# Opening of a one-core decoder layer: loads in another order, weights prepared one by one, and products nobody reads among the first transpositions

## The chip, the cores and the metric

The program runs on one core of one Trainium2 chip. The metric is the device time of one execution in microseconds (us), where lower is better. Medians over several executions are compared. The profile records one execution with the hardware profiler; its span runs from the first to the last recorded instruction.

## The reference, cut to what matters

The input `x` has 32 sequences of 128 tokens with 128 features; `ctx_1024` has the same shape. The layer has three parts, each followed by adding the input and a layer norm:

```python
x = _layernorm(x + _L0_attn_ref(x, W_in, conv_w, conv_b, dt_bias, A_log, D, norm_scale, W_out))  # state space mixer
x = _layernorm(x + _L0_xattn_ref(x, ctx_1024, ctx_1024, wq, wk, wv, wo))                         # 16-head causal attention
x = _layernorm(x + _L0_ffn_ref(x, router_w, gate_w, up_w, down_w))                               # 8 experts, top 2
```

Only the first part is touched by the change. In it `zxbcdt = u @ W_in` gives three things: a gate `z`, the channels `xBC` and two step sizes `dt` per token. A causal convolution of four taps with bias `conv_b` and a SiLU run over `xBC`; `dt` goes through `softplus(dt + dt_bias)` and is multiplied by `-exp(A_log)`; then follow a decaying sum over earlier tokens, a skip with `D`, the gate, a root-mean-square norm with `norm_scale`, and `@ W_out`.

## The kernel before

**Stages.** The first part takes the 32 sequences in 16 pairs, the attention does the same, and the experts take 71 tiles of 128 tokens. Each engine has its own program, written out by hand, and the programs meet in semaphores. Nothing is scheduled: an engine does its instructions in the order of the code, and a wait holds everything behind it on that engine.

**The opening** is what the change touches. It is all that comes before the loop over pairs, and has these streams:

- SyncE (`block.sync`, L396) issues the loads on one queue: x groups 0 and 1 (four sequences each, 256 KB, L398), `w_in` (128x642, 321 KB, L399), the convolution weights `cw` (128x1536, 768 KB, L400), the bias `cb` (128x384, 192 KB, L402), `w_out`, `nscale`, and three loads of 1 KB each, `a_log`, `dt_bias` and `d_skip` (L403 to L407). Then come x groups 2 to 7 (L409), the attention weights (L411) and the router weight (L412). Behind them stand nine stores `slots<-pad_rows` of up to 2145 KB that clear the experts' rows (L416); they wait for constants of GpSimd.
- GpSimd (L538) writes constants, first `ident` and `ident_bf` (identities in float32 and bfloat16), and later the `ua` tiles (L602), which need `dt`.
- TensorE (L683) turns each x group with four transpositions into one PSUM bank (L691), and forms the `dt` products of the group before it: four products of 128x128 with 128x2 in `dt_products` (L679), recorded as eight because float32 takes two passes. After the eight groups it turns the attention and router weights (L701, L705). Then it waits for all 24 steps of weight preparation and runs the front of pair 0: `front_bc` (L742, L745), `front_z` (L754), and `front_x` twice (L761, L764). The loop body follows with `seg` (L776 to L780), the front of the next pair piece by piece, and `yy` (L790).
- ScalarE (L1047) loads a function table and evicts each turned group to `xT` (L1051). After that it makes `xh`, the rounded half of the first two pairs (`hi`, L1058), three steps on `dt` (L1065 to L1069), a second table load (L1070), the five weight evictions (L1126, L1128), and `tanh_bc`, `z_copy`, `tanh_x` and `xdt_step` for pair 0.
- VectorE (L1303) waits for all small loads, prepares the weights in 24 steps (`prep`, L1306, each waiting for the one before it), then makes `xl`, the remainder of `xh` (`lo`, L1340), then `dt_v` (L1347) and the rest of the `dt` chain, then `gate_bc`, `gate_x` and `w_step` for pair 0.

**What pair 0 waits for.** `seg(0,0)` needs `gate_bc` (VectorE, behind `tanh_bc`) and `ua` (GpSimd, behind the `dt` chain). `yy(0,0)` needs `w_sb`, which goes through `e_step` (L1098), `w_step` (L1380) and GpSimd's `skip_step` (L607).

## Time and profile before

| what | us |
|---|---|
| median of 3 runs | 713.2 |
| lowest and highest run | 707.08, 713.41 |
| the profiled execution | 711.92 |
| its span | 710.2 |
| TensorE busy in the span | 635.9 (90%) |

The profiled execution took 1.72 us more than its span, and is 1.28 us below the median of the runs. A row of the chain view says what the end of the program waited for, in order of time: start, length, and the engine or transfer. A row of the timeline has start, length, engine, line, operation, and in brackets the idle time before it and what ended that. The granted clock in the windows view is a share of full speed: 1.00 is 2.4 GHz and 0.50 is 1.2 GHz.

### The profile page before, as it was taken

Reading aid. Unit: us, or ns where it says so; the run is one execution under the profiler, and the core shown is the slowest. Engines: PE = TensorE matmul, PEld = TensorE weight load, DVE = VectorE, ACT = ScalarE, POOL = GpSimd, SP = SyncE. Lnnn points to the kernel's source line nnn. Section 1 sums busy time; section 2 is a strip of 40 time slices with the busy share of each in tenths; the row PEclk is TensorE's granted clock in tenths of the full one; section 3 lists DMA queues with packets and bytes.
Section 4 is the critical chain, followed back from the end, with each engine's and each line's share of the span. In section 5 each row is a group of like instructions: output and inputs, shape, how many; then the busy total and the mean of one; then the engine's idle time right before and its main releaser. Section 6 shows DMA issues by size and latency. Waiting matters only on the chain.

```text
span 710.2 us, 21473 instructions
## 1 busy us (share of the span) xinstructions
PE 635.9 (90%) x6952; PEld 573.3 (81%) x6999; DVE 429.2 (60%) x1542; ACT 338.8 (48%) x897; POOL 275.9 (39%) x442
## 2 busy tenths in 40 slices
PE   4999999999687999999999997649999999999953
PEld 4999999998466787777777775549999999999942
DVE  3557777776744778777878875514444444444436
ACT  2355555555153656665665654423333333333317
POOL 8157666665100322233332234503343434334420
PEclk9999999999698999999999999979999999999977
DMA  7999997000686564555654530946666767676545
GB/s 215 194 190 179 179 183 129 0 0 17 156 200 137 133 158 131 152 141 156 158 151 127 136 95 29 292 143 217 225 222 223 248 224 238 226 240 226 189 164 207
DMA packets 136973, 117.67 MB, mean 166 GB/s; under 512 B 44397, under 2 KB 107637, under 8 KB 136933
## 3 DMA queue, kind: packets, MB, share of 16 engines
q1 hardware_dynamic: 131524, 107.97, 59.3%
q0 software_dynamic: 4320, 8.92, 4.3%
q8 instruction: 23, 0.38, 0.2%
q10 hardware_dynamic: 1088, 0.26, 0.2%
q14 instruction: 18, 0.14, 0.1%
HBM read 39.99 MB, written 37.50 MB: 109 GB/s over the span
## 4 chain that ended last, share of the span: by engine, by line
PE 75%; DVE 7%; DMA 7%; SPq 5%; issue 3%; ACT 2%; POOL 0%; DVEq 0%; ACTq 0%; POOLq 0%
PE bank L1025 17%; PE bank L1034 9%; PE bank L764 6%; PE bank L849 4%; PE bank L745 3%; PE bank L872 3%; PE bank L869 3%; PE bank L885 3%; PE bank L846 2%; PE bank L889 2%; PE bank L790 2%; PE bank L801 2%; PE bank L728 2%; SPq L481 2%; DMA stack<-scr 2%
## 5 line engine op out<-in xcount | busy, mean ns | idle before, releaser
L1025 PE MATMUL bank<-xeT,w_now 128*128 128x128 f32 x1136 | 140.4, 277 | 0.0
L1025 PEld LDWEIGHTS bank<-xeT,w_now 128*128 128x128 f32 x1136 | 134.4, 194 | 0.0
L1472 DVE TENSOR_REDUCE mx<-bank 128x4 f32<-128x512 f32 x128 | 86.5, 686 | 48.4 <-PE bank L849 47.1
L1635 DVE TENSOR_TENSOR hid<-sg,bank 128x512 f32<-128x512 f32 x71 | 48.9, 688 | 96.7 <-PE bank L1025 78.3
L335 POOL TENSOR_TENSOR spare_pool<-minus_half 1x1 f32<-1x1 f32 x87 | 15.9, 183 | 222.8 <-DVE y_out L1642 109.7
L1183 ACT ACTIVATE pT<-bank 128x512 f32<-128x512 f32 x128 | 72.4, 592 | 43.3 <-PE bank L872 43.1
L671 POOL DMA_INDIRECT parts<-y_out,part_i x71 | 69.8, 983 | 31.4 <-issue 30.1
L1034 PE MATMUL bank<-w_all,hid 128*128 x568 | 76.6, 278 | 1.9 <-issue 0.9
L1034 PEld LDWEIGHTS bank<-w_all,hid 128*128 128x128 f32 x568 | 69.0, 192 | 4.1 <-issue 3.8
L652 POOL DMA_INDIRECT slots<-row,slot_i x64 | 62.7, 980 | 19.5 <-issue 19.2
L1270 ACT ACTIVATE xeT<-bank 128x128 f32<-128x128 f32 x71 | 19.7, 278 | 104.0 <-PE bank L1006 104.0
L849 PE MATMUL bank<-stack 72*128 72x128 bf16 x512 | 52.1, 226 | 7.7 <-DMA stack<-scr 3.5
L1277 ACT ACTIVATE sg<-bank 128x512 f32<-128x512 f32 x71 | 42.4, 597 | 31.4 <-PE bank L1025 31.4
L849 PEld LDWEIGHTS bank<-stack 72*128 72x128 bf16 x512 | 41.4, 101 | 18.6 <-issue 2.8
L872 PEld LDWEIGHTS bank<-stack 74*128 74x128 bf16 x512 | 39.7, 97 | 15.8 <-issue 0.5
L872 PE MATMUL bank<-stack 74*128 74x128 bf16 x512 | 49.8, 219 | 0.2 <-issue 0.2
L869 PE MATMUL bank<-mask_k,ident_bf 128*128 128x512 bf16 x126 | 48.3, 383 | 0.5 <-DMA stack<-nm_T 0.5
L602 POOL TENSOR_TENSOR ua<-upto,dt_parts 128x512 fp32r<-128x512 f32 x32 | 34.0, 1063 | 14.7 <-DVE dt_parts L1360 14.7
L846 PE MATMUL bank<-mask_q,ident_bf 128*128 128x512 bf16 x84 | 33.9, 404 | 6.4 <-DMA stack<-scr 6.2
L764 PE MATMUL bank<-wconv_h,xh 128*128 128x256 f32 x128 | 38.7, 302 | 0.0
L764 PE MATMUL bank<-wconv_h,xl 128*128 128x256 f32 x128 | 36.0, 281 | 0.0
L764 PE MATMUL bank<-wconv_l,xh 128*128 128x256 f32 x128 | 36.0, 281 | 0.0
(254 smaller groups left out, 1484.5 us busy)
## 6 DMA issues: line engine op xcount, KB each, us to landing
w_now<-w_all SPq DMA_DIRECT2D x71, 512.0 KB
stack<-scr SPq DMA_DIRECT2D x192, 96.0 KB
slots<-pad_rows SPq DMA_DIRECT2D x8, 2145.0 KB, 31.1
xs_in<-slots SPq DMA_DIRECT2D x71, 65.0 KB
y_in<-parts SPq DMA_DIRECT2D x16, 256.0 KB, 5.2
scr<-qk_part SPq DMA_DIRECT2D x16, 192.0 KB, 2.3
scr<-qk_part SPq DMA_DIRECT2D x32, 96.0 KB, 2.4
x_nat<-in_x_dram SPq DMA_DIRECT2D x8, 256.0 KB, 6.0
```

The lines of the kernel that those rows point to most:

```text
L652: nc.gpsimd.indirect_dma_start(out=slots, out_offset=bass.IndirectOffsetOnAxis(ap=slot_i[p][:, 2 * j + k:2 * j + k + 1], axis=0), in_=row[ ...
L671: nc.gpsimd.indirect_dma_start(out=parts, out_offset=bass.IndirectOffsetOnAxis(ap=part_i[q][:, 0:1], axis=0), in_=y_out[q][:, :], in_offse ...
L764: last = pe.matmul(o, xx[p][:, j, k:k + S], wt[:, k, 0:DI], start=False, stop=(k == TAPS - 1 and wt is wconv_l))
L846: pe.matmul(b[:, :], ident_bf[:, :], mask_q[:, :, :], start=True, stop=False)
L849: last = pe.matmul(b[:, q * P:(q + 1) * P], stack[p][0][0:KROWS, j, h, :], stack[p][1][0:KROWS, j, h, :], start=False, stop=(q == HG - 1))
L869: pe.matmul(b[:, :], ident_bf[:, :], mask_k[:, :, :], start=True, stop=False)
L872: last = pe.matmul(b[:, q * P:(q + 1) * P], stack[p][1][:, j, h, :], stack[p][0][:, j, h, :], start=False, stop=(q == HG - 1))
L1025: last = pe.matmul(b[:, c * P:(c + 1) * P], w_now[q][:, k, c * P:(c + 1) * P], xeT[q][:, :], start=True, stop=True)
L1034: last = pe.matmul(bank[4][:, 0:D], hid[q % 2][:, c * P:(c + 1) * P], mine[:, 0, c * P:(c + 1) * P], start=(c == 0), stop=(c == FC - 1))
L1183: nc.scalar.activation(pT[j][:, g, :], bank[4 + g % 2][:, :], ACT.Exp, scale=HD ** -0.5).then_inc(p_r, 1)
L1472: nc.vector.tensor_reduce(mx[j][:, HG * g:HG * g + HG], bank[2 + g % 2][:, :].rearrange("p (h k) -> p h k", h=HG), AX_X, ALU.max).then_inc ...
L1635: nc.vector.tensor_tensor(hid[q % 2][:, :], sg[q % 2][:, :], bank[2][:, :], ALU.mult).then_inc(m_hid, 1)
```

## The change

It edits the opening only; the loops are left as they are.

1. SyncE's order of loads becomes x group 0, `w_in`, `cb`, x groups 1 and 2, `cw`, x groups 3 to 7. The five small loads move to ScalarE's queue, between its first table load and its first eviction. `cb` and `cw` get semaphores of their own.
2. GpSimd makes `ident_bf` first and `ident` second. TensorE waits for these two alone, and no longer for `after_f`, `upto` and `future`.
3. A new function `keep_busy` writes products of `ident_bf` with itself repeated four times (128x512 in bfloat16) into bank 7, which nothing reads before it is overwritten: eight at the start, one ahead of groups 1, 2, 4, 5, 6 and 7, and six ahead of group 3, 20 in all.
4. VectorE no longer waits for all small loads at its start. It prepares `w_in`'s part once `w_in` is there, then the bias, then the convolution weights: 15 steps (`PREP_FRONT`), for which TensorE now waits in place of 24. Behind them come `lo` for the first two pairs, then the remaining five steps that `seg` needs (`after` and four memsets), then `dt_v`, and last the four steps on `w_out` and `d_diag`.

```diff
@@ -36,6 +36,7 @@
 POOLN = 5 * 2 + 2 + 4 + 4 + 4 + 4 + 2
 POOL1 = 18
 PREP = 24
+PREP_FRONT = 15
 C2N = 9
 C3N = 10
 RT = 15
@@ -258,7 +259,7 @@
         s_w = sem("weights_loaded")
-        s_win = sem("w_in_loaded")
+        s_win, s_cb, s_cw = sem("w_in_loaded"), sem("conv_bias_loaded"), sem("conv_weights_loaded")
         s_xl = f_ld = [sem(f"x_or_parts_loaded{g}") for g in range(NB // 4)]
         s_pool = sem("pool_consts")
         s_prep = sem("dve_prep")
@@ -394,19 +395,17 @@
         @block.sync
         def _(sp):
-            for g in range(2):
+            def load_x(g):
                 sp.dma_start(x_nat[:, 4 * g:4 * g + 4, :], x_rows[:, 4 * g:4 * g + 4, :]).then_inc(s_xl[g], 16)
+            load_x(0)
             sp.dma_start(w_in[:, :], t["L0_attn_W_in"]).then_inc(s_win, 16)
+            sp.dma_start(cb[:, :], t["L0_attn_conv_b"][None, :].to_broadcast([P, CC])).then_inc(s_cb, 16)
+            load_x(1)
+            load_x(2)
             sp.dma_start(cw[:, :, :].rearrange("p k c -> p (k c)"),
-                         t["L0_attn_conv_w"].rearrange("k a c -> a (k c)").to_broadcast([P, TAPS * CC])).then_inc(s_w, 16)
-            sp.dma_start(cb[:, :], t["L0_attn_conv_b"][None, :].to_broadcast([P, CC])).then_inc(s_w, 16)
-            sp.dma_start(w_out[:, :, :], t["L0_attn_W_out"].rearrange("(h p) e -> p h e", p=P)).then_inc(s_w, 16)
-            with nc.allow_non_contiguous_dma(reason="256 scales, once"):
-                sp.dma_start(nscale[:, :], t["L0_attn_norm_scale"].rearrange("(h p) -> p h", p=P)).then_inc(s_w, 16)
-            for dst, name in ((a_log, "A_log"), (dt_bias, "dt_bias"), (d_skip, "D")):
-                sp.dma_start(dst[:, :], t["L0_attn_" + name][None, :].to_broadcast([P, NH])).then_inc(s_w, 16)
-            for g in range(2, NB // 4):
-                sp.dma_start(x_nat[:, 4 * g:4 * g + 4, :], x_rows[:, 4 * g:4 * g + 4, :]).then_inc(s_xl[g], 16)
+                         t["L0_attn_conv_w"].rearrange("k a c -> a (k c)").to_broadcast([P, TAPS * CC])).then_inc(s_cw, 16)
+            for g in range(3, NB // 4):
+                load_x(g)
             for k in ("wq", "wk", "wv", "wo"):
                 sp.dma_start(wx_nat[k][:, :], t["L0_xattn_" + k]).then_inc(s_wx, 16)
             sp.dma_start(rw_nat[:, :], t["L0_ffn_router_w"]).then_inc(rw_ld, 16)
@@ -550,8 +549,8 @@
                     nc.gpsimd.affine_select(out=tile, in_=tile, compare_op=op, fill=fill, base=base,
                                             pattern=pattern, channel_multiplier=cm).then_inc(s_pool, 1)
                 written[0] += 1
+            const(ident_bf[:, :], [(ALU.not_equal, 0, [[-1, P]], 1, 1.0)], 0.0)
             const(ident[:, :], [(ALU.not_equal, 0, [[-1, P]], 1, 1.0)], 0.0)
-            const(ident_bf[:, :], [(ALU.not_equal, 0, [[-1, P]], 1, 1.0)], 0.0)
             const(after_f[:, :], [(ALU.is_gt, 0, [[-1, P]], 1, 0.0)], 1.0)
             const(upto[:, :, :], [(ALU.is_ge, 0, [[0, 2 * NH], [1, P]], -1, 0.0)], 1.0)
             const(future[:, :, :], [(ALU.is_gt, 0, [[0, NH], [-1, P]], 1, 0.0)], NEG)
@@ -682,8 +681,15 @@
         @block.tensor
         def _(pe):
-            pe.wait_ge(s_pool, 10)
+            def keep_busy(number):
+
+                for _ in range(number):
+                    pe.matmul(bank[7][:, :], ident_bf[:, :], ident_bf[:, None, :].to_broadcast([P, 4, P]), start=True, stop=True)
+            pe.wait_ge(s_pool, 2)
+            keep_busy(8)
+            pe.wait_ge(s_pool, 4)
             for g in range(NB // 4):
+                keep_busy({0: 0, 3: 6}.get(g, 1))
                 pe.wait_ge(s_xl[g], 16)
                 if g >= 2:
                     pe.wait_ge(s_xT, g - 1)
@@ -705,7 +711,7 @@
             pe.transpose(bank[5][:, 0:NE], rw_nat[:, :], ident[0:NE, 0:NE]).then_inc(s_wT, 1)
-            pe.wait_ge(s_prep, PREP)
+            pe.wait_ge(s_prep, PREP_FRONT)
             pe.wait_ge(s_pool, POOL1)
             def front_tr(n, p, k):
@@ -1046,11 +1052,16 @@
         @block.scalar
         def _(act):
             nc.scalar.preload_act_table_set("natural_log_exp_and_others")
+            for dst, name in ((a_log, "A_log"), (dt_bias, "dt_bias"), (d_skip, "D")):
+                act.dma_start(dst[:, :], t["L0_attn_" + name][None, :].to_broadcast([P, NH])).then_inc(s_w, 16)
+            act.dma_start(w_out[:, :, :], t["L0_attn_W_out"].rearrange("(h p) e -> p h e", p=P)).then_inc(s_w, 16)
+            with nc.allow_non_contiguous_dma(reason="256 scales, once"):
+                act.dma_start(nscale[:, :], t["L0_attn_norm_scale"].rearrange("(h p) -> p h", p=P)).then_inc(s_w, 16)
             for g in range(NB // 4):
                 act.wait_ge(s_xtr, g + 1)
                 nc.scalar.activation(xT[:, 4 * g:4 * g + 4, :], bank[g % 2][:, :].rearrange("p (b s) -> p b s", b=4),
                                      ACT.Copy).then_inc(s_xT, 1)
-            act.wait_ge(s_w, 16 * 7)
+            act.wait_ge(s_w, 16 * 5)
             nc.scalar.activation(a_neg[:, :], a_log[:, :], ACT.Exp)
             def hi(n, p):
                 if not isinstance(n, int) or n >= 2:
@@ -1309,43 +1320,45 @@
                 ins.then_inc(s_prep, 1)
                 dve.wait_ge(s_prep, made[0])
-            dve.wait_ge(s_w, 16 * 7)
             dve.wait_ge(s_win, 16)
-            dve.wait_ge(s_pool, 10)
             prep(nc.vector.tensor_copy(wz_h[:, :], w_in[:, 0:DI]))
             prep(nc.vector.tensor_tensor(wz_l[:, :], w_in[:, 0:DI], wz_h[:, :].bitcast(F32), ALU.subtract))
-            for k in range(TAPS):
-                prep(nc.vector.tensor_tensor(wconv[:, k, :], cw[:, k, :], w_in[:, ZX:ZX + CC], ALU.mult))
+            dve.wait_ge(s_cb, 16)
             prep(nc.vector.tensor_copy(cb_part[0][:, :], cb[:, :]))
-            prep(nc.vector.tensor_copy(wconv_h[:, :, :], wconv[:, :, :]))
-            prep(nc.vector.tensor_tensor(wconv_l[:, :, :], wconv[:, :, :], wconv_h[:, :, :].bitcast(F32), ALU.subtract))
-
             prep(nc.vector.tensor_tensor(cb_rest[:, :], cb[:, :], cb_part[0][:, :], ALU.subtract))
             prep(nc.vector.tensor_copy(cb_part[1][:, :], cb_rest[:, :]))
             prep(nc.vector.tensor_tensor(cb_part[2][:, :], cb_rest[:, :], cb_part[1][:, :], ALU.subtract))
+            dve.wait_ge(s_pool, 10)
             prep(nc.vector.tensor_scalar(cb_rows[:, :], cb_part[0][:, :], ident[:, 0:1], None, ALU.mult))
             for i in (1, 2):
                 prep(nc.vector.scalar_tensor_tensor(out=cb_rows[:, :], in0=cb_part[i][:, :], scalar=ident[:, i:i + 1],
                                                     in1=cb_rows[:, :], op0=ALU.mult, op1=ALU.add))
+            dve.wait_ge(s_cw, 16)
+            for k in range(TAPS):
+                prep(nc.vector.tensor_tensor(wconv[:, k, :], cw[:, k, :], w_in[:, ZX:ZX + CC], ALU.mult))
+            prep(nc.vector.tensor_copy(wconv_h[:, :, :], wconv[:, :, :]))
+            prep(nc.vector.tensor_tensor(wconv_l[:, :, :], wconv[:, :, :], wconv_h[:, :, :].bitcast(F32), ALU.subtract))
+            assert made[0] == PREP_FRONT, made[0]
+            def lo(n, p):
+                dve.wait_ge(split_hi, n + 1)
+                nc.vector.tensor_tensor(xl[p][:, :, TAPS - 1:TAPS - 1 + S], xT[:, bass.ds(n * 2, 2), :],
+                                        xh[p][:, :, TAPS - 1:TAPS - 1 + S].bitcast(F32), ALU.subtract).then_inc(split_lo, 1)
+
+            dve.wait_ge(s_pool, POOL1)
+            lo(0, 0)
+            lo(1, 1)
             prep(nc.vector.tensor_copy(after[:, :], after_f[:, :]))
             for p in range(2):
                 prep(nc.vector.memset(b_sb[p][NS:P, :], 0.0))
                 prep(nc.vector.memset(c_sb[p][NS:P, :], 0.0))
+            dve.wait_ge(s_dtps, NB // 4)
+            dve.wait_ge(s_w, 16 * 5)
+            nc.vector.tensor_tensor(dt_v[:, :, :], bank[6][:, 0:NB * NH].rearrange("p (b h) -> p b h", h=NH),
+                                    dt_bias[:, None, :].to_broadcast([P, NB, NH]), ALU.add).then_inc(s_dt, 1)
             for h in range(NH):
                 prep(nc.vector.tensor_scalar(w_out[:, h, :], w_out[:, h, :], nscale[:, h:h + 1], None, ALU.mult))
                 prep(nc.vector.tensor_scalar(d_diag[:, h, :], ident[:, :], d_skip[:, h:h + 1], None, ALU.mult))
             assert made[0] == PREP, made[0]
-            def lo(n, p):
-                dve.wait_ge(split_hi, n + 1)
-                nc.vector.tensor_tensor(xl[p][:, :, TAPS - 1:TAPS - 1 + S], xT[:, bass.ds(n * 2, 2), :],
-                                        xh[p][:, :, TAPS - 1:TAPS - 1 + S].bitcast(F32), ALU.subtract).then_inc(split_lo, 1)
-
-            dve.wait_ge(s_pool, POOL1)
-            lo(0, 0)
-            lo(1, 1)
-            dve.wait_ge(s_dtps, NB // 4)
-            nc.vector.tensor_tensor(dt_v[:, :, :], bank[6][:, 0:NB * NH].rearrange("p (b h) -> p b h", h=NH),
-                                    dt_bias[:, None, :].to_broadcast([P, NB, NH]), ALU.add).then_inc(s_dt, 1)
             dve.wait_ge(s_dtx, 3)
             nc.vector.scalar_tensor_tensor(out=dt_v[:, :, :], in0=dt_v[:, :, :], scalar=0.0, in1=dt_e[:, :, :],
                                            op0=ALU.max, op1=ALU.add).then_inc(s_dt, 1)
```

On TensorE, the start of the program up to x group 3, before the change (`bank<-ident,x_nat` are transpositions, `bank<-w_in,xT` the `dt` products):

```order
2 L691 MATMUL bank<-ident,x_nat 128x128 x8
3 L679 MATMUL bank<-w_in,xT 128x2 x4
4 L691 MATMUL bank<-ident,x_nat 128x128 x4
5 L679 MATMUL bank<-w_in,xT 128x2 x4
6 L691 MATMUL bank<-ident,x_nat 128x128 x4
```

and the same place after it (`bank<-ident_bf` are the products nobody reads):

```order
2 L687 MATMUL bank<-ident_bf 128x512 x8
3 L697 MATMUL bank<-ident,x_nat 128x128 x4
4 L687 MATMUL bank<-ident_bf 128x512
5 L697 MATMUL bank<-ident,x_nat 128x128 x4
6 L678 MATMUL bank<-w_in,xT 128x2 x4
7 L687 MATMUL bank<-ident_bf 128x512
8 L697 MATMUL bank<-ident,x_nat 128x128 x4
9 L678 MATMUL bank<-w_in,xT 128x2 x4
10 L687 MATMUL bank<-ident_bf 128x512 x6
11 L697 MATMUL bank<-ident,x_nat 128x128 x4
```

The order of the real work is the same; 16 of the 20 added products stand ahead of x group 3.

On VectorE, from the last large weight step to the end of the `dt` chain, before the change (`xl` is `lo`, `dt_v<-bank` opens the `dt` chain):

```order
11 L1328 SCALAR_TENSOR_TENSOR cb_rows<-cb_part,ident,cb_rows 128x384 x2
12 L1330 CAST after<-after_f 128x128
13 L1332 MEMSET b_sb 64x256
14 L1333 MEMSET c_sb 64x256
15 L1332 MEMSET b_sb 64x256
16 L1333 MEMSET c_sb 64x256
17 L1335 TENSOR_SCALAR w_out<-w_out,nscale 128x128
18 L1336 TENSOR_SCALAR d_diag<-ident,d_skip 128x128
19 L1335 TENSOR_SCALAR w_out<-w_out,nscale 128x128
20 L1336 TENSOR_SCALAR d_diag<-ident,d_skip 128x128
21 L1340 TENSOR_TENSOR xl<-xT,xh 128x2x128 x2
22 L1347 TENSOR_TENSOR dt_v<-bank,dt_bias 128x64
```

and after it:

```order
11 L1340 TENSOR_TENSOR wconv_l<-wconv,wconv_h 128x1536
12 L1344 TENSOR_TENSOR xl<-xT,xh 128x2x128 x2
13 L1350 CAST after<-after_f 128x128
14 L1352 MEMSET b_sb 64x256
15 L1353 MEMSET c_sb 64x256
16 L1352 MEMSET b_sb 64x256
17 L1353 MEMSET c_sb 64x256
18 L1356 TENSOR_TENSOR dt_v<-bank,dt_bias 128x64
19 L1359 TENSOR_SCALAR w_out<-w_out,nscale 128x128
20 L1360 TENSOR_SCALAR d_diag<-ident,d_skip 128x128
21 L1359 TENSOR_SCALAR w_out<-w_out,nscale 128x128
22 L1360 TENSOR_SCALAR d_diag<-ident,d_skip 128x128
```

The pair of `xl` moved ahead of the five small steps, so these now stand between `xl` and `dt_v`; the four steps on `w_out` and `d_diag` moved behind `dt_v`.

On SyncE, the loads of the opening before the change:

```order
2 L398 DMA x_nat<-in_x_dram 128x4x128 x2
3 L399 DMA w_in<-in_L_attn_W_in_dram 128x642
4 L400 DMA cw<-in_L_attn_conv_w_dram 128x1536
5 L402 DMA cb<-in_L_attn_conv_b_dram 128x384
6 L403 DMA w_out<-in_L_attn_W_out_dram 128x2x128
7 L405 DMA nscale<-in_L_attn_norm_scale_dram 128x2x1
8 L407 DMA a_log<-in_L_attn_A_log_dram 128x2
9 L407 DMA dt_bias<-in_L_attn_dt_bias_dram 128x2
10 L407 DMA d_skip<-in_L_attn_D_dram 128x2
11 L409 DMA x_nat<-in_x_dram 128x4x128 x6
```

and after it:

```order
2 L399 DMA x_nat<-in_x_dram 128x4x128
3 L401 DMA w_in<-in_L_attn_W_in_dram 128x642
4 L402 DMA cb<-in_L_attn_conv_b_dram 128x384
5 L399 DMA x_nat<-in_x_dram 128x4x128 x2
6 L405 DMA cw<-in_L_attn_conv_w_dram 128x1536
7 L399 DMA x_nat<-in_x_dram 128x4x128 x5
```

Five loads left this queue, and x groups 1 and 2 now stand ahead of `cw`, x group 3 right behind it.

## Rows read from the trace of the kernel before

**Rows 1.** Chain that ended last, in order of time: start us, length us, what.
```profile
6.90 5.97 DMA x_nat<-in_x_dram
...
15.53 0.95 PE bank L691 x4
...
26.30 3.20 PE bank L679 x16
...
30.66 0.33 PE bank L742
30.98 2.56 PE bank L745 x12
...
37.70 0.22 PE bank L776 x2
...
41.09 0.51 PE bank L790 x4
...
47.29 1.43 PE bank L745 x12
```

**Rows 2.** Windows view; PE is the third column, the granted clock the third last.
```profile
30.60:34.10 3.50, 3.50 (x18) 3.50 (x18) 1.02 (x6) 2.55 (x8) 2.04 (x2) 1.00 1.27 176
34.10:37.60 3.50, 3.50 (x31) 3.41 (x30) 1.22 (x3) 1.52 (x4) 0.00 (x0) 1.00 1.27 201
...
447.00:448.00 1.00, 0.53 (x3) 0.19 (x3) 0.00 (x0) 0.56 (x2) 0.83 (x2) 0.90 0.79 241
```

**Rows 3.** Timeline of TensorE, transpositions of two experts' weights.
```profile
444.10 2.80 PE L982 MATMUL bank<-ident,w_nat 128*128 128x128 f32 x12
...
449.01 1.53 PE L982 MATMUL bank<-ident,w_nat 128*128 128x128 f32 x12 [0.52 <-DMA w_nat<-in_L_ffn_down_w_dram]
```

**Rows 4.** Timeline of GpSimd, second identity of the opening.
```profile
1.91 0.29 POOL L550 TENSOR_SCALAR_AFFINE_SELECT ident_bf<-ident_bf 128x128 bf16<-128x128 bf16 x1
```

**Rows 5.** x loads: x group 0 (issued at 0.78 us), then groups 6 and 7.
```profile
DMA to landing us min/median/max: 2.8/2.8/2.8
...
L409 SPq DMA_DIRECT2D x_nat<-in_x_dram x2: 727/1280/1834, 10.1 to 12.0; - x2
...
DMA to landing us min/median/max: 5.2/5.8/6.3
```

**Rows 6.** A load issued from ScalarE's queue, later in the program: ns minimum, median, maximum.
```profile
L1205 ACTq DMA_DIRECT2D stack<-nm_T x32: 621/624/1266, 190.5 to 430.2; - x32
```

**Rows 7.** Timeline of VectorE, ScalarE and GpSimd: weight steps, dt chain, pair 0.
```profile
12.95 2.33 DVE L1318 TENSOR_TENSOR wconv<-cw,w_in 128x384 f32<-128x384 f32 x4
...
18.14 1.76 DVE L1321 TENSOR_TENSOR wconv_l<-wconv,wconv_h 128x1536 fp32r<-128x1536 f32 x1
...
23.17 0.23 DVE L1330 CAST after<-after_f 128x128 fp32r<-128x128 f32 x1
...
24.97 0.28 DVE L1335 TENSOR_SCALAR w_out<-w_out,nscale 128x128 f32<-128x128 f32 x1
...
27.46 0.77 DVE L1340 TENSOR_TENSOR xl<-xT,xh 128x256 fp32r<-128x256 f32 x2 [1.24 <-ACT xh L1058]
...
29.54 0.22 DVE L1347 TENSOR_TENSOR dt_v<-bank,dt_bias 128x64 f32<-128x64 f32 x1 [1.31 <-PE bank L679]
...
32.59 0.21 ACT L1128 ACTIVATE rw_T<-bank 128x8 f32<-128x8 f32 x1
...
33.64 0.39 ACT L1074 ACTIVATE t_bc<-bank 128x256 f32<-128x256 f32 x1 [0.85 <-PE bank L745]
...
34.63 0.60 ACT L1080 ACTIVATE z_sb<-bank 128x512 f32<-128x512 f32 x1 [0.60 <-PE bank L754]
...
37.06 0.70 ACT L1091 ACTIVATE xdt<-x_s,dt_half 128x128 f32<-128x128 f32 x2 [0.49 <-DVE x_s L1374]
37.73 0.38 ACT L1084 ACTIVATE t_x<-bank 128x256 f32<-128x256 f32 x1
...
40.10 0.73 POOL L607 TENSOR_TENSOR w_sb<-w_sb,d_diag 128x256 f32<-128x256 f32 x1 [6.23 <-DVE w_sb L1380]
```

More of the change, by code:

```diff
@@ L1329, in _ @@
                                                     in1=cb_rows[:, :], op0=ALU.mult, op1=ALU.add))
-            prep(nc.vector.tensor_copy(after[:, :], after_f[:, :]))
-            for p in range(2):
-                prep(nc.vector.memset(b_sb[p][NS:P, :], 0.0))
-                prep(nc.vector.memset(c_sb[p][NS:P, :], 0.0))
-            for h in range(NH):
-                prep(nc.vector.tensor_scalar(w_out[:, h, :], w_out[:, h, :], nscale[:, h:h + 1], None, ALU.mult))
-                prep(nc.vector.tensor_scalar(d_diag[:, h, :], ident[:, :], d_skip[:, h:h + 1], None, ALU.mult))
-            assert made[0] == PREP, made[0]
+            dve.wait_ge(s_cw, 16)
[4 more added lines that the diff above has]
+            assert made[0] == PREP_FRONT, made[0]
             def lo(n, p):
@@ L1345, in _ @@
             lo(1, 1)
+            prep(nc.vector.tensor_copy(after[:, :], after_f[:, :]))
+            for p in range(2):
+                prep(nc.vector.memset(b_sb[p][NS:P, :], 0.0))
+                prep(nc.vector.memset(c_sb[p][NS:P, :], 0.0))
             dve.wait_ge(s_dtps, NB // 4)
+            dve.wait_ge(s_w, 16 * 5)
             nc.vector.tensor_tensor(dt_v[:, :, :], bank[6][:, 0:NB * NH].rearrange("p (b h) -> p b h", h=NH),
                                     dt_bias[:, None, :].to_broadcast([P, NB, NH]), ALU.add).then_inc(s_dt, 1)
+            for h in range(NH):
+                prep(nc.vector.tensor_scalar(w_out[:, h, :], w_out[:, h, :], nscale[:, h:h + 1], None, ALU.mult))
+                prep(nc.vector.tensor_scalar(d_diag[:, h, :], ident[:, :], d_skip[:, h:h + 1], None, ALU.mult))
+            assert made[0] == PREP, made[0]
             dve.wait_ge(s_dtx, 3)
```

## The prediction

> **What bounds the kernel now.** I read first the chain of waits in order of time, then the granted clock by stretches, then the timeline of the opening engine by engine. From 12.9 us on, the chain is TensorE without a gap: transpositions, `dt` products, weights, the front of pair 0, and the loop [rows 1]. Ahead of it stands a wait of 5.97 us for x group 2, which lands at 12.87 us. So every microsecond taken from TensorE's opening is one from the end, as long as nothing else becomes late.
>
> The opening runs at the lower level of TensorE's clock, 1.2 GHz. The same 12 products of `front_bc` end in 2.56 us for pair 0 and in 1.43 us later [rows 1]; two stretches of 3.50 us on either side of 34.1 us hold 18 and 31 records [rows 2]. The granted clock reads 1.00 in both, so for the opening the pace is the evidence, not that column. The clock rose after the wide products of the front had run without a gap from 30.66 us; the transpositions and two-column products ahead of them, also without a gap, had not raised it. Later, where the column does move (0.90 in the window at 447 us, a mixture of 0.50 and 1.00), 12 transpositions take 2.80 us before the rise and the next 12 take 1.53 us [rows 2, 3]. There the rise came after transpositions with nothing narrow between them.
>
> **Clock and products.** `ident_bf` was ready at 2.20 us [rows 4]; made first, it is ready at about 1.5 us (one identity less, some 0.7 us). A product of 512 columns costs at the lower level twice 2.56/12, that is 0.43 us, and at the upper level twice 1.43/12, 0.24 us. Eight from 1.6 us end at 5.0 us. x group 0 lands at 0.78 + 2.8 = 3.6 us [rows 5], so its transpositions (0.95 us) and the ninth wide product follow at once. I take it that this dense run raises the clock by about 7 us, and that the products ahead of each group keep it there.
>
> At the lower level a group costs (26.30 - 0.95 - 15.53)/4 = 2.46 us [rows 1]. By 1.53/2.80 it becomes 1.35 us, of which 0.52 us are transpositions and 0.83 us `dt` products; with its wide product it is 1.59 us. No row shows these two-column products at the upper level. They may not follow the clock at all (3.20/16 us each, 1.60 us a group): four groups then cost 3.1 us more. I take the scaled value, because the transpositions of rows 3 load the same 128x128 float32 weights.
>
> **Loads.** x groups 6 and 7 land at 16.4 and 17.2 us [rows 5], so from group 2 on a load of 256 KB lands every (17.2 - 12.87)/5 = 0.87 us. TensorE reaches group 3 at about 10.8 us: 6.4 us at the end of the ninth product, two groups with a product between them, then six products. Group 3's x must be there too. At the earliest it lands at the pace of 0.87 us per 256 KB from group 0 on, 2.05 MB later, at 10.6 us. At the latest it lands as it does now, 12.87 + 0.87 = 13.7 us, if the small loads cost the same from another queue. Nearest is the row of x group 2 at 12.87 us: group 3 has one x load more ahead of it, and `w_out` and four tiny loads less in its queue. I take 12.0 us. The other x loads come faster than TensorE then needs them (0.87 against 1.59 us).
>
> On this the Trainium skill, "DMA: Bandwidth & Descriptors", section "Issuing engines are not separate DMA queues", says that loads from any engine run on the same DMA engines, and that another issuer saves only issue time. By that sentence group 3 would land at the late end and the result would be 704.0 us.
>
> ScalarE pays for the issues: five at 0.62 us, at worst 1.27 us each [rows 6], keep it until about 5 us, at worst about 8.4 us. The first eviction is needed by `dt` products that TensorE reaches at about 7 us. At the median the issues cost nothing; at the worst these products come 2 us later, of which the wait for group 3 hides 1.2 us. I take the median. The steps on the convolution weights (2.33 us, 1.76 us [rows 7], and an estimate of 1 us for the cast between them) end by 18 us if `cw` lands just ahead of x group 3; `lo` comes at 20 us, so they are covered, and so is the change from 24 to 15 steps.
>
> **The sum on TensorE.** From 12.0 us: group 3 takes 1.35 us, groups 4 to 6 take 3 x 1.59, then one product and the last transpositions 0.24 + 0.52, to 18.9 us (26.30 now). Two groups of `dt` products and the weights (1.16 us now, 0.64 us then) lead to 21.2 us, where the front starts now at 30.66. The front takes 37.70 - 30.66 = 7.04 us, half of it at the lower level; at the upper it is 1.5 us shorter. `seg` would start at 26.7 us in place of 37.70, and `yy` 3.39 us later, at 30.1 in place of 41.09. That is 11.0 us.
>
> **What is late next.** The change puts `after` and the four memsets between `lo` and `dt_v`; before, they were done long ahead. From the last transposition to the end of `lo` it takes 28.23 - 26.30 = 1.93 us, and the five steps 24.97 - 23.17 = 1.80 us [rows 1, 7]. So `dt_v` starts at 18.9 + 3.73 = 22.6 us, 2.1 us after its products are ready. Behind it on ScalarE stand the `dt` steps, the second table load and five evictions, 32.80 - 29.54 = 3.26 us, to 25.9 us. Only then come `tanh_bc` 0.39, `z_copy` 0.60, `tanh_x` 0.38, the gate 0.49 and `xdt` 0.70, and from the second `tanh_x` to the end of `skip_step` 40.83 - 37.73 = 3.10 us [rows 7]. That ends at 31.5 us, and `yy` waits for it: 1.4 us of the 11.0 are given back. `ua` and `gate_bc`, on which `seg` waits, are late by about half a microsecond, inside this. The gain is 41.09 - 31.5 = 9.6 us. Made against the profiled execution it gives 711.92 - 9.6 = **702.3 us** (the span of 710.2 us and the 1.72 us around it shrink and stay), 1.4% below it and 1.5% below the median of the runs. With group 3 started at 10.8 or 13.7 us it is 701.1 or 704.0 us; with `dt` products that don't follow the clock, 705.4 us.
>
> **The rivals.**
>
> *The clock rises and falls again.* TensorE may idle ahead of x group 3, and the two-column products are most of a group. If it falls at group 3, the rest costs 2.46 us a group and 0.43 us a product: the last transposition ends at 24.5 us, the front starts at 28.9 us, `yy` at 39.3 us, a gain of 1.8 us, 710.1 us. A fall half way gives 706 us. For it: in rows 2 and 3 only stretches without narrow products show a rise. Against it: the products stand in every group.
>
> *The clock does not rise before the front: slower.* Then the 20 products are a pure cost on TensorE at 0.43 us, 8.6 us, against the time that it now idles for loads. Eight products, then group 0, two groups with a product each and six products end at 14.3 us, later than x group 3; then 2.46 + 4 x 2.89 us, 1.6 us of `dt` products and 1.16 us put the front at 31.1 us, 0.4 us later than now: 712.4 us. It decides if TensorE's pace in the first group after the eight products is 0.95 us for four transpositions and stays so.
>
> The Trainium skill, "TensorE: Matmul & The Clock Gate", section "Part 4: PE-mode transpose", says that the full clock does not engage for transpositions. By that rule this rival would hold, at 712.4 us. The trace does not agree at 447 us, where a dozen take 1.53 us [rows 3], so I give it little.
>
> *The gain is lost later*, in a wait at the start of attention or the experts: about 712 us. Nothing after the opening is timed from the start, but the low-clock stretches there can move.
>
> **How the numbers follow.** The forecast has 0.66 (701 to 705.4 us), the falling clock 0.20 (704 to 710), no rise 0.10, a loss later 0.04. Executions of the kernel before differ by 6.3 us, so I widen the forecast's own ends by about 3 us. The range is 697.5 to 710.2 us: it takes in the falling clock and leaves out the last two cases. A measurement of this kernel can tell about 1% from no change, so below 704.8 us is faster: nine tenths of the forecast and a quarter of the falling clock, 0.64. Slower by over 1% would take 719 us, which no case gives: 0.02. The rest, 0.34, is within 1%.
>
> **What would show it.** In the changed kernel: four transpositions of an x group in about 0.5 us from group 1 or 2 on; a wait for x group 3 until about 12 us; the last transposition at 18.9 us and the front's start near 21 us, with 12 products in 1.43 us at once; `dt_v` starting about 2 us after its products, and `yy` of pair 0 waiting for `skip_step` by over 1 us, near 31.5 us. Groups at 2.5 to 2.9 us behind group 3 would prove the falling clock; a first `yy` near 41 us would prove me wrong.

## The result and the profile of the changed kernel

The changed kernel takes 708.23 us (median of 20 runs, 701.98 to 721.51) and the kernel before 711.25 us (20 runs, 707.08 to 716.38). The ratio is 0.9945, with a 95% interval of 0.9922 to 0.9969: 0.55% faster, where 1.4 to 1.5% was forecast. Seven of the changed kernel's 20 runs, each over 1.5% above its fastest, are left out of this ratio, as such runs are of the later ones, but not of the medians (whose own ratio is 0.9958), and what lengthened them is not known. The profiled execution took 706.67 us, with a span of 704.9 us (710.2 before).

The chain in order of time (start us, length us, what) shows the new opening. It answers to [rows 1].

```profile
2.33 7.70 DMA x_nat<-in_x_dram
...
10.07 1.11 PE bank L697 x4
11.18 1.50 PE bank L678 x8
...
15.48 2.58 PE bank L687 x6
...
18.91 0.90 PE bank L678 x8
...
20.05 0.44 PE bank L697 x4
20.49 0.79 PE bank L678 x8
...
24.44 0.45 PE bank L697 x4
...
26.04 0.76 DVE xl L1344 x2
26.80 0.15 DVE after L1350
...
28.51 0.24 DVE dt_v L1356
...
29.62 1.28 ACT L1081
...
36.36 0.74 POOL w_sb L606
...
37.14 0.71 PE bank L796 x4
```

L697 transposes, L678 is the `dt` products, L687 the wide products, L796 the first `yy`. Three things are to be seen. The chain begins with a wait for an x load again, now group 1, which lands at 10.03 us. Four transpositions and eight `dt` products take 1.11 + 1.50 us at 10.07 us but 0.44 + 0.79 us from 20.05 us on. From 24.9 us on the chain is no longer TensorE, as it was before: it runs through `after` and the memsets to `dt_v`, then through ScalarE and GpSimd to the first `yy`. That `yy` starts at 37.14 us in place of 41.09 [rows 1], 3.95 us earlier, and 0.55% of 711.25 us is 3.9 us. The spans of the two profiles differ by more, 5.3 us; the 1.35 us that the opening does not explain came behind it, where two profiles of one kernel below differ by 3.9 us. So the gain is made in the opening, and no loss behind it is seen.

The timeline of TensorE shows where it idled (in brackets the idle time ahead and what ended it):

```profile
1.56 3.60 PE L687 MATMUL bank<-ident_bf 128*128 128x512 bf16 x8 [1.56 <-POOL ident_bf L549]
4.95 0.82 PE L697 MATMUL bank<-ident,x_nat 128*128 128x128 f32 x4
7.31 0.39 PE L687 MATMUL bank<-ident_bf 128*128 128x512 bf16 x1 [1.55 <-DMA w_in<-in_L_attn_W_in_dram]
10.07 1.11 PE L697 MATMUL bank<-ident,x_nat 128*128 128x128 f32 x4 [2.37 <-DMA x_nat<-in_x_dram]
```

And windows of the same kernel (the third last column is the granted clock, the last two the busy share of the DMA engines and GB/s):

```profile
4.50:5.00 0.50, 0.50 (x3) 0.17 (x2) 0.00 (x0) 0.00 (x0) 0.41 (x1) 1.00 0.07 11
5.00:8.50 3.50, 1.15 (x6) 0.62 (x5) 0.72 (x2) 0.60 (x1) 2.81 (x12) 1.00 0.89 278
8.50:9.00 0.50, 0.00 (x0) 0.00 (x0) 0.14 (x1) 0.00 (x0) 0.48 (x1) 0.79 1.09 336
9.00:18.50 9.50, 8.43 (x35) 6.66 (x36) 9.08 (x13) 1.19 (x2) 8.51 (x17) 0.50 0.86 253
18.50:19.00 0.50, 0.50 (x5) 0.50 (x4) 0.50 (x1) 0.05 (x1) 0.00 (x0) 0.50 0.00 0
19.00:24.00 5.00, 5.00 (x46) 4.78 (x47) 0.74 (x1) 2.29 (x4) 0.00 (x0) 1.00 1.11 235
```

The pace shows that the clock had reached its upper level by the ninth product (0.39 us alone; at the lower level such a record reads 0.59). The column of the granted clock can't show a first rise: in these openings it reads 1.00 up to the first fall, at either pace. TensorE then waited 1.55 us for `w_in` and 2.37 us for x group 1. In the second wait, at about 8.8 us, the clock fell to 1.2 GHz and stayed there until 19.0 us, although from 10.07 us on TensorE had no gap. The first row shows a second thing: from 4.5 to 5.0 us the DMA engines are all but idle, although `w_in`, `cb` and two x loads have been issued by 3.35 us; in the kernel before the same half microsecond reads a share of 0.81. That kernel has a dip of its own just ahead of it, 0.23 from 4.0 to 4.5 us, so the fuller comparison is that from 2.5 to 3.0 us: a share of 0.40 here and of 1.09 there.

### The profile page after: what moved, and what is told of

It reads as the page before. It is cut to its first block, busy times and chain, and to the rows that moved or that the text cites. A ratio compares the mean times of both kernels' runs of the same rounds, so it can differ in the third digit from the quotient of the medians.

```text
span 704.9 us, 21516 instructions
## 1 busy us (share of the span) xinstructions
PE 636.0 (90%) x6972; PEld 568.8 (81%) x7019; DVE 429.4 (61%) x1542; ACT 337.8 (48%) x897; POOL 276.8 (39%) x442
## 4 chain that ended last, share of the span: by engine, by line
PE 72%; DVE 8%; DMA 7%; SPq 6%; issue 4%; ACT 3%; POOL 0%; DVEq 0%; ACTq 0%; POOLq 0%
PE bank L1031 18%; PE bank L1040 9%; PE bank L770 6%; PE bank L855 3%; PE bank L751 3%; PE bank L891 3%; PE bank L875 3%; PE bank L878 3%; PE bank L895 2%; SPq L480 2%; PE bank L796 2%; PE bank L852 2%; PE bank L807 2%; SPq L449 2%; PE bank L734 1%
```

## The experiments

My theory after this trace: the wide products do raise the clock, and what spoils the change is the idle time at `w_in` and x group 1, in which it falls. The rivals: the fall was a matter of one execution; the products are worth nothing at all; the loss is on VectorE (`dt_v`) and not on TensorE. Each expectation names its own theories. No kernel leaves out any of the computation; the wide products write a bank that nobody reads.

**The changed kernel once more.** `e12_after_again` is the changed kernel without an edit.

> The changed kernel itself, a second profile. Theory A: TensorE idles over 1 us for w_in and again for x group 1, the clock falls there, and groups behind run at 2.3 to 2.8 us until the clock rises again, at a place that may differ from 19 us; ratio 0.992 to 0.997. Rival (the fall was a matter of that one execution): groups of 1.5 us from the first on, first yy near 33 us.

707.65 us (12 runs), before 709.75 (17 runs), ratio 0.9942 [0.9903, 0.9981]. TensorE's timeline and a window:

```profile
7.66 0.39 PE L687 MATMUL bank<-ident_bf 128*128 128x512 bf16 x1 [1.65 <-DMA w_in<-in_L_attn_W_in_dram]
10.61 1.12 PE L697 MATMUL bank<-ident,x_nat 128*128 128x128 f32 x4 [2.56 <-DMA x_nat<-in_x_dram]
...
37.77 0.71 PE L796 MATMUL bank<-w_sb,xdt 128*128 128x128 f32 x4 [0.46 <-POOL w_sb L606]
```

```profile
9.50:19.50 10.00, 8.89 (x37) 7.12 (x38) 9.58 (x13) 1.20 (x2) 8.25 (x16) 0.50 0.77 228
```

The same waits, the same fall, the same ten microseconds at the lower level. It was not one execution.

**The wait filled.** `e5_fill_wait`, and the same kernel again as `e10_fill_again` on another chip:

```diff
-                keep_busy({0: 0, 3: 6}.get(g, 1))
+                keep_busy({0: 0, 1: 10, 3: 6}.get(g, 1))
 ...
                 if g == 0:
+                    keep_busy(8)
                     pe.wait_ge(s_win, 16)
```

> The changed kernel with 18 more products nobody reads where TensorE waits for w_in and for x group 1 (8 ahead of the wait for w_in, 10 ahead of group 1). My theory now: the clock rises at about 5 us and falls because TensorE waits there; with the wait filled it stays at the upper level, groups take 1.5 us from x group 1 (10 us) on, the last transposition ends at 20 to 21 us in place of 24.9, the first yy starts at 32.5 to 33.5 us in place of 37.1, and it does so in nearly every execution; median about 4 us below the changed kernel's. Rival: the clock falls anyway between the groups, whose products of two columns outweigh the one wide product; then the last transposition ends at 25 us or later, no gain.

> The kernel with the wait for w_in and x group 1 filled (18 wide products), once more, on the chip of the changed kernel's own runs. Theory A: ratio against the kernel before 0.980 to 0.988, and at least 0.006 below the changed kernel in the same call; x groups of 1.25 us and the first yy at 33 us. Rival (the first timing was a lucky stretch): within 0.004 of the changed kernel.

701.68 us (7 runs) against 712.42 (11 runs), ratio 0.9826 [0.9801, 0.9852]; and 700.54 us (6 runs) against 709.75, ratio 0.9873 [0.9828, 0.9919], beside 0.9942 for the changed kernel in that call. TensorE in `e10_fill_again`, and a window:

```profile
5.81 4.37 PE L687 MATMUL bank<-ident_bf 128*128 128x512 bf16 x18
10.01 0.61 PE L697 MATMUL bank<-ident,x_nat 128*128 128x128 f32 x4
10.46 0.95 PE L678 MATMUL bank<-w_in,xT 128*128 128x2 f32 x8
...
32.75 0.71 PE L797 MATMUL bank<-w_sb,xdt 128*128 128x128 f32 x4 [0.49 <-POOL w_sb L606]
```

```profile
9.50:19.50 10.00, 10.00 (x85) 8.67 (x82) 9.62 (x12) 3.43 (x6) 7.99 (x16) 1.00 0.83 237
```

Both windows of 9.50 to 19.50 us hold a busy TensorE; this one is at 1.00 and holds 85 records, that of the changed kernel 37 at 0.50. Group 1 starts as in the changed kernel's first profile (10.01 against 10.07 us), so what was bought is the clock, and the first `yy` comes at 32.75 us, 4.4 us before the changed kernel's 37.14. That settles the main question: the two waits as the change left them, through the clock, cost it more than half of what it could give. One thing it does not settle: the fill takes away idle time and adds wide products at once, and no run tells the two apart. It also does more than hold a clock that is up: the four transpositions of group 0 took 1.06 us in both profiles of this kernel, against 0.61 us for group 1, so the clock rose only while the fill was running.

**The small loads behind the x loads.** `e1_small_last`: the five loads leave ScalarE's queue and are issued by SyncE after x group 7.

```diff
             for g in range(3, NB // 4):
                 load_x(g)
+            for dst, name in ((a_log, "A_log"), (dt_bias, "dt_bias"), (d_skip, "D")):
+                sp.dma_start(dst[:, :], ...).then_inc(s_w, 16)
+            ...
-            for dst, name in ((a_log, "A_log"), (dt_bias, "dt_bias"), (d_skip, "D")):
-                act.dma_start(dst[:, :], ...).then_inc(s_w, 16)
-            ...
```

> The changed kernel with one thing different: the five small loads are issued by SyncE behind x group 7, and ScalarE issues none. In the changed kernel x group 1 lands at 10.03 us and w_in at 7.3 us, the clock rises at about 5.3 us and falls at about 8.8 us while TensorE waits. Theory A (the small loads from ScalarE's queue hold back the large ones): w_in lands by 6 us, x group 1 by 7.5 us, the clock doesn't fall, or falls only at the wait for group 3; the last transposition ends at 19 to 21 us in place of 24.9, and the first yy starts at 31.5 to 33.5 us in place of 37.1; about 4 us faster than the changed kernel. Theory B (w_in and cb stand ahead of x group 1, and their bytes hold it back): x group 1 still lands at 9 to 10 us, the clock falls as before, first yy at about 37 us, no gain.

711.49 us (12 runs) against 711.54 (34 runs), ratio 0.9981 [0.9945, 1.0017]: no gain. The row of the first reader of `w_in` on VectorE, first in the changed kernel, then here (min/median/max ns, first and last start us):

```profile
L1324 DVE CAST wz_h<-w_in x1: 294/294/294, 7.3 to 7.3; 128x256 fp32r<-128x256 f32 x1
```

```profile
L1324 DVE CAST wz_h<-w_in x1: 294/294/294, 4.5 to 4.5; 128x256 fp32r<-128x256 f32 x1
```

TensorE's timeline here, and windows:

```profile
8.21 1.12 PE L702 MATMUL bank<-ident,x_nat 128*128 128x128 f32 x4 [2.78 <-DMA x_nat<-in_x_dram]
...
13.48 2.72 PE L692 MATMUL bank<-ident_bf 128*128 128x512 bf16 x6
```

```profile
4.50:5.00 0.50, 0.50 (x6) 0.42 (x5) 0.47 (x2) 0.00 (x0) 0.44 (x1) 1.00 0.68 130
...
8.00:26.00 18.00, 17.79 (x79) 15.43 (x79) 8.98 (x12) 3.49 (x6) 8.98 (x19) 0.50 0.90 211
26.00:34.00 8.00, 8.00 (x38) 7.45 (x39) 3.88 (x16) 3.16 (x9) 0.00 (x0) 0.50 1.26 182
```

The loads did come earlier, `w_in` by 2.9 us and x group 1 by 1.8 us (8.21 against 10.03), and the hole at 4.5 us is gone (share 0.68). But one wait is left, 2.78 us for x group 1, and the clock fell in it. This time neither the six products at 13.48 us (2.72 us, lower level) nor the single ones raised it again: it was low until 35.0 us, and the first `yy` came at 42.36 us. Theory A was right on the loads, though x group 1 was expected by 7.5 us, and wrong on the clock and the gain: the earlier loads were worth nothing while the clock fell all the same. The profiled execution, at 714.43 us, is the longest of the twelve (the shortest took 704.0), so the clock need not have stayed low as long in the others.

**The small loads on ScalarE's queue alone.** `e4_before_small_act`: the kernel before with only that move.

> The kernel before with one part of the change alone: the five small loads issued by ScalarE. Theory A: the loads issued at the same time by SyncE slow down; x group 1 lands at 7 us or later in place of 4.4 us and w_in at 8 us or later in place of 6.5 us, while x group 2 comes earlier than 12.9 us, by about 1 to 2 us, so the first yy moves by about as much. Theory B: x groups 0 and 1 and w_in land as in the kernel before (3.6, 4.4, 6.5 us), and x group 2 lands at about 10 us, 2 to 3 us earlier.

712.06 us (12 runs), ratio 1.0004 [0.9971, 1.0037]. x group 1 lands at 7.8 us (4.4 before) and `w_in` at 8.8 us (6.54 before); the hole is here too:

```profile
4.50:5.00 0.50, 0.00 (x0) 0.00 (x0) 0.00 (x0) 0.00 (x0) 0.41 (x1) 1.00 0.10 19
```

So the hole and the late loads go with the five issues from ScalarE, with or without the rest of the change. Here they cost no time, since x group 2 lands at 12.6 us as before (12.87) and TensorE waits for it anyway.

**No wide products.** `e2_no_wide`: `keep_busy` issues none.

> The changed kernel without the 20 products nobody reads. If these products are what the change is worth, the whole opening runs at the lower level: groups of 2.46 us from x group 1 at 10.0 us on, the last transposition ends at about 26 us, the front starts at about 30 us with 12 products in 2.56 us, first yy at about 40 us, within 1 us of the kernel before (41.1 us). If the loads alone bring the gain, the first yy is at about 37 us as in the changed kernel.

709.65 us (12 runs), ratio 0.9971 [0.994, 1.0001]. The opening runs at 2.45 us a group throughout; x group 1 is waited for 3.97 us; the first `yy` starts at 39.91 us on the chain. Counted on the chain, the other parts of the change give 1.2 us of the first `yy`, the 20 products as placed 2.8 us more, 18 further ones 4.4 us more.

**VectorE's small steps ahead of `lo`.** `e3_prep_ahead` moves `after` and the four memsets there in the changed kernel, `e7_fill_prep_ahead` and `e11_prep_again` in the filled one:

```diff
+            prep(nc.vector.tensor_copy(after[:, :], after_f[:, :]))
+            for p in range(2):
+                prep(nc.vector.memset(b_sb[p][NS:P, :], 0.0))
+                prep(nc.vector.memset(c_sb[p][NS:P, :], 0.0))
             def lo(n, p):
```

> The changed kernel with the cast of after and the four memsets ahead of lo again, where VectorE waits 6.3 us for ScalarE. My theory: dt_v starts 1.7 us earlier, at about 26.8 us in place of 28.5, the wait of TensorE for skip_step ahead of the first yy goes, and the first yy starts at 36.0 us in place of 37.1, bound by TensorE's own front; the execution is about 1.1 us faster. Rival: another wait on ScalarE (its second table load behind the dt steps) keeps the first yy above 36.8 us.

> The filled wait together with the cast of after and the four memsets ahead of lo. Each alone should add: with the clock held, dt_v starts 1.7 us earlier than with the filled wait alone, TensorE's own front bounds the first yy at 31 to 32 us, 1.1 to 1.5 us earlier. Rival: the chain behind dt_v on ScalarE still ends later than TensorE's front, then 0.5 us or less.

> The same with the cast of after and the four memsets ahead of lo on VectorE. Theory A: the first yy about 1.2 us earlier than in the kernel with the fill alone at equal landing of x group 1, with no wait for skip_step; ratio 0.0015 lower, inside the interval. Rival (the late dt_v costs nothing, another wait takes its place): first yy within 0.3 us of it.

`e3_prep_ahead`: 708.94 us (11 runs), ratio 0.9907 [0.9866, 0.9948], not told apart from the changed kernel; in its profile `dt_v` did start 1.5 us earlier, at 26.99 us, but the clock fell a second time at about 26.1 us and the first `yy` came at 38.98 us (36.0 expected), so that profile says nothing on what the steps are worth. The filled kernels can be compared, since in their profiles the clock did not fall in the opening. `e11_prep_again`:

```profile
10.55 0.60 PE L697 MATMUL bank<-ident,x_nat 128*128 128x128 f32 x4
...
32.07 0.68 PE L797 MATMUL bank<-w_sb,xdt 128*128 128x128 f32 x4
```

From group 1 to the first `yy` it takes 32.07 - 10.55 = 21.52 us, without a wait for `w_sb`; without this edit 32.75 - 10.01 = 22.74 us. The late `dt_v` costs about 1.2 us (the first pair of kernels gives 22.71 and 21.55, the same). The timings cannot show so little: 700.47 us (6 runs), ratio 0.9852 [0.9816, 0.9887], and 700.99 us (6 runs), 0.9865 [0.9827, 0.9902], beside 0.9826 and 0.9873.

**More products, and x group 1 second.** `e6_fill_two` has the fill, two products ahead of each group in place of one, and two ahead of the last `dt` products. `e8_x1_second` loads x group 1 second and the small loads last, with the steps of VectorE moved and `{0: 0, 1: 1, 2: 5, 3: 12}` as table. `e9_x1_fill` is that with eight products ahead of the wait for `w_in` and `{0: 0, 2: 6, 3: 6}`, else 1.

> As the kernel before in this list, with two wide products in place of one ahead of groups 2 and 4 to 7, and two ahead of the last dt products. If one product a group holds the clock, this costs about 1.6 us at the upper level (7 products of 0.22 us) on TensorE and the same or a little more at the first yy. If the clock falls between groups with one product, this version keeps it, and the last transposition ends near 21.5 us where the other's ends at 25 us or later.

> All that the study points to: x group 1 second in SyncE's queue, the five small loads behind x group 7 on SyncE's queue, products that fill the waits for groups 2 and 3 (5 and 12) and two ahead of each later group and the last dt products, and the steps of after and the memsets ahead of lo. Expected: x group 1 lands by 5 us, w_in by 6 us, the clock rises by 5 us and holds; group 3 starts at 11.5 to 13 us, the last transposition ends at 19 to 20.5 us, first yy at 30 to 32 us, about 697 to 699 us where the changed kernel has about 706. Rival: x group 2 or 3 lands later than 14 us behind cw, then the first yy is at 33 us or later and the gain over the version with the filled wait is nothing.

> The changed kernel with x group 1 loaded second, the five small loads issued by SyncE behind x group 7, the small steps on VectorE ahead of lo, and eight wide products ahead of the wait for w_in. Theory A (dense products raise the clock, and it holds as long as TensorE waits nowhere ahead of them): no wait of over 0.5 us in the opening, groups of 1.5 us, last transposition at 17 to 19 us and the first yy at 28 to 31 us; ratio 0.980 to 0.985. Rival (the rise is not set by what TensorE does, and comes at 18 to 19 us whatever is done): transpositions at 0.85 to 1.06 us a group up to 18 us, first yy at 36 us or later, ratio 0.990 or above.

`e6_fill_two`: 704.9 us (6 runs), 0.9869 [0.9829, 0.9908], first `yy` at 34.22 us, a microsecond and more behind the single fill. The clock did not fall in that profile, nor in those of the single fill, so there a further product was only a price, 0.21 us each; the timings don't tell the two apart.

`e8_x1_second`: 706.93 us (6 runs), 0.9862 [0.9812, 0.9912], where 697 to 699 us was expected. The profiled execution took 707.26 us, near the median, and its first `yy` starts at 36.96 us in place of 30 to 32:

```profile
4.95 1.06 PE L702 MATMUL bank<-ident,x_nat 128*128 128x128 f32 x4
6.85 0.61 PE L692 MATMUL bank<-ident_bf 128*128 128x512 bf16 x1 [0.85 <-DMA w_in<-in_L_attn_W_in_dram]
...
11.76 1.06 PE L702 MATMUL bank<-ident,x_nat 128*128 128x128 f32 x4
...
14.18 4.28 PE L692 MATMUL bank<-ident_bf 128*128 128x512 bf16 x12
18.30 0.60 PE L702 MATMUL bank<-ident,x_nat 128*128 128x128 f32 x4
```

Here the same eight products had not raised the clock when TensorE came to wait for `w_in`: after that wait of 0.85 us the ninth product still took 0.61 us, and groups 1 and 2 kept the lower pace. The rise came only within the twelve products ahead of group 3. In `e12_after_again` too group 0's transpositions took 1.06 us, but there the ninth product, after 1.65 us of idle time, took 0.39 us. So eight products do not raise the clock in every execution, and what decides it is open.

`e9_x1_fill`: 701.49 us (6 runs), 0.987 [0.9832, 0.9907]. Its opening is the fastest up to the last group, whose transpositions start at 18.83 us, but the first `yy` comes at 32.14 us, no earlier than in `e11_prep_again` and later than the 28 to 31 us expected. VectorE is one reason:

```profile
15.46 2.39 DVE L1340 CAST wconv_h<-wconv 128x1536 fp32r<-128x1536 f32 x1
17.88 1.76 DVE L1341 TENSOR_TENSOR wconv_l<-wconv,wconv_h 128x1536 fp32r<-128x1536 f32 x1
...
21.48 0.77 DVE L1349 TENSOR_TENSOR xl<-xT,xh 128x256 fp32r<-128x256 f32 x2
```

VectorE works with hardly a pause, and `xl` (`lo`) waits for the weights and the small steps. TensorE waits 0.24 us for it. The clock is the larger reason: it was low from 21.7 to 25.1 us, across the start of the front. On the chain the front's first product and the 12 of `front_bc` read so here and, below, in `e11_prep_again`:

```profile
22.05 0.37 PE bank L754
22.42 2.56 PE bank L757 x12
```

```profile
23.39 0.21 PE bank L749
23.61 1.43 PE bank L752 x12
```

The front starts 1.34 us earlier than in `e11_prep_again`, and these 13 products alone give 1.29 us of it back. With TensorE's opening this short VectorE's preparation of the weights ends just behind it, but how much it would cost with the clock up was not measured.

The versions that beat both kernels are thus the filled ones with one product a group, at about 700.5 to 701.7 us; which of them is best these runs don't tell.

## Why the prediction was wrong, point by point

**The step that failed** is "I take it that this dense run raises the clock by about 7 us, and that the products ahead of each group keep it there". Its first half held in both profiles of the changed kernel: eight products ended at 5.0 us and the clock had risen by the ninth (it did not in `e8_x1_second`, so this was no safe step either). Its second half took for granted that TensorE finds `w_in` and x group 1 there, so that it reaches group 3 at 10.8 us; for that, x group 1 was needed at 6.4 us. It landed at 10.03 us, `w_in` at 7.3 us. x group 0, taken at 3.6 us, came at 4.8, behind the eight products and so at no cost. Of the 3.6 us by which x group 1 was late, 1.8 go with the small loads on ScalarE's queue (8.21 us without them) and the other 1.8 are left with the new order, in which `w_in` and `cb`, 513 KB, are issued ahead of x group 1. I bounded x group 3 only, and the row that would have warned me was in the trace of the kernel before, where `w_in` landed at 6.54 us behind two x groups:

```profile
6.54 1.12 PE L691 MATMUL bank<-ident,x_nat 128*128 128x128 f32 x4 [0.40 <-DMA w_in<-in_L_attn_W_in_dram]
```

**What took its place.** The forecast's last transposition was due at 18.9 us and ended at 24.9. The rival that the clock rises and falls again was the right one, at the wrong place: the fall came ahead of group 1 and not of group 3, in a wait, and the clock came back at 19.0 us, so that the price was 39.3 us forecast for `yy` against 37.14 us. I gave this rival 0.20, and it is owed to this rival alone that 708.23 us lies in the range. With the wait filled, most of the gain of 9.6 us is there: the first `yy` at 32.75 us is 8.3 us earlier than before. That the two ratios, 0.9826 and 0.9873, hold the forecast 0.986 between them is in part luck, since that kernel has 18 products more than the forecast's and gets x group 1 at 10 us.

**The pace of a group** at the upper level was right: 0.44 + 0.79 us, with its wide product 1.47, against 0.52 + 0.83 and 1.59. The two-column products do follow the clock.

**Cost of the issues on ScalarE**: right for ScalarE itself. Five issues of 0.43 to 0.49 us were over by 3.25 us, and no eviction was late for them. What they did to the loads of SyncE beside them, x group 1 and `w_in`, was taken as nothing and was not; only for x group 3 did I allow for it.

**x group 3** was taken at 12.0 us and landed at 14.0, past even the late end of 13.7; TensorE was by then too late to wait for it. The Trainium skill, "DMA: Bandwidth & Descriptors", section "Issuing engines are not separate DMA queues", holds that loads of all issuers share the same engines, and by that sentence x group 3 stood at the late end; the trace, with 14.0 us, is nearest to that end. The sentence also has another issuer save time at issue; in the runs here `w_in`, a load of the first issuer, came 2.9 us later with the second one (7.3 against 4.45 us).

**What is late next**: right, but for one size. `dt_v` starts at 28.51 us, 3.6 us after the last transposition (3.7 forecast), and `yy` waits for `w_sb`, the last part of `skip_step`, though by 0.47 us, where over 1 us was forecast. From the last transposition's end to `yy` it takes 37.14 - 24.89 = 12.25 us, 12.6 forecast. The 1.4 us that this gives back measured 1.2.

**The rival without a rise** ahead of the front, which would have made the kernel slower, did not come in the changed kernel, whose wide products raised the clock by the ninth; the first 17 us of `e8_x1_second` went as this rival says. The Trainium skill, "TensorE: Matmul & The Clock Gate", section "Part 4: PE-mode transpose", says that the full clock does not engage for transpositions; the trace here does not agree, with four in 0.44 us from 20.05 us on. How such an opening would go at the lower level is seen in `e1_small_last`, whose first `yy` at 42.36 us is 1.4 us later than before (40.93 us on the same view).

**A loss later** did not come either. From the first `yy` to the end of the span it takes 704.9 - 37.14 = 667.8 us, and 667.4 to 668.6 us in `e7_fill_prep_ahead`, `e9_x1_fill`, `e10_fill_again`, `e11_prep_again` and `e12_after_again`, against 710.2 - 40.93 = 669.3 us in the kernel before. `e5_fill_wait`'s own profile is the exception, with 705.7 - 33.26 = 672.4 us. TensorE's waits for the loads `stack` early in the attention come to 12.6 us in it and to 9.7 us in `e10_fill_again`, the same kernel; where the rest of those 4 us went was not followed.

## What to carry to other kernels

In this kernel products that nobody reads were worth most in the waits: list, for the first microseconds, every load that TensorE waits for and when it lands, and fill each of these waits, since two unfilled ones of 1.6 and 2.4 us cost more than half of the gain. A load that is "moved out of the way" to another engine's queue is not out of the way; look at when the loads of the first queue land afterwards. When an opening is shortened, read the other engines' preparation and the clock again: here TensorE began to wait for VectorE, by 0.24 us, as soon as its part was down to 19 us, and a fall of the clock took back more than that.

## What the runs showed of the hardware that I had not expected

- After a fall the clock does not come back as soon as TensorE has no more gaps. It took from 10.07 to 19.0 us in the changed kernel, from 10.61 to 19.75 us in its second profile, and from 8.21 to 35.0 us in `e1_small_last`, which has the same products in the same order. What decides it is open.
- Nor do eight wide products in a row always raise it. In `e1_small_last`, `e6_fill_two` and `e9_x1_fill` the four transpositions behind them ran at the upper pace (0.60 to 0.63 us); in `e5`, `e7`, `e10` and `e11` they took 1.06 to 1.08 us and the clock rose in the products that followed; in `e8_x1_second` it rose only at about 17 us.
- It can also fall with no long wait ahead of it: at about 26.1 us in `e3_prep_ahead`, where TensorE had no gap from 19 us on, and at 21.7 us in `e9_x1_fill`, behind the last `dt` products and ahead of a gap of 0.24 us. In the five profiles with the fill (`e5`, `e6`, `e7`, `e10`, `e11`) it did not.
- Five loads issued by ScalarE, four of them of 1 KB, beside those of SyncE go with DMA engines that stand nearly still from 4.5 to 5.0 us (share 0.07 in the changed kernel and 0.10 in `e4_before_small_act`, against 0.68 and 0.81 without them) and with x groups 0 and 1 and `w_in` landing 1.2 to 3.4 us later; SyncE's issue of `cw` alone takes 2.39 us in the changed kernel and 0.50 us in `e1_small_last`. Why was not settled: no run kept the issuer and changed the size or the number of these loads, and none issued them as early from SyncE, so the issuer and the moment are not told apart.
